# T4' for the second pair: made by GpSimd behind the clearing of b_now, in place of VectorE

**Profile.** The page is one execution under the profiler, slowest core; times in us unless marked ns, Lnnn a source line. Parts: engine busy times, 40 slices in busy tenths (PEclk is TensorE's granted clock), DMA queues, the critical chain, the costliest instruction groups (busy, mean ns, idle before and its releaser), DMA issues.

```text
span 1570.8 us, 35092 instructions
## 1 busy us (share of the span) xinstructions
PE 1554.8 (99%) x9692; PEld 1407.5 (90%) x9692; DVE 986.8 (63%) x1760; ACT 742.7 (47%) x1757; POOL 258.8 (16%) x468
## 2 busy tenths in 40 slices
PE   9899999999999999999999999999999999999998
PEld 7789999999999999999999999999999999999987
DVE  7856656656666666666566565666666665665663
ACT  5544444444444444444444444444444444444443
POOL 3211111111111111111111111111111111111110
PEclk9999999999999999999999999999999999999999
DMA  6333433333333333334333333333333333333332
GB/s 225 106 117 123 131 113 124 129 106 122 127 116 127 121 120 129 115 125 132 106 129 125 110 123 122 120 128 118 123 130 115 123 133 101 126 128 112 126 124 82
DMA packets 96118, 192.91 MB, mean 123 GB/s; under 512 B 18746, under 2 KB 51924, under 8 KB 96108
## 3 DMA queue, kind: packets, MB, share of 16 engines
q1 hardware_dynamic: 96108, 192.80, 37.3%
HBM read 124.46 MB, written 68.27 MB: 123 GB/s over the span
## 4 chain that ended last, share of the span: by engine, by line
PE 96%; DVE 2%; DMA 1%; ACT 1%; SPq 0%; issue 0%; POOL 0%; DVEq 0%; ACTq 0%
PE bank L984 79%; PE bank L1039 11%; PE bank L1041 4%; PE bank L1033 1%; PE bank L994 1%; PE bank L1066 0%; DVE xs L746 0%; DMA raw<-wt_dram 0%; DMA a_raw<-at_dram 0%; DVE g L746 0%; DVE w_narrow L746 0%; DVE raw L746 0%; SPq L276 0%; ACT w_wide L501 0%; DVE w_wide L746 0%
## 5 line engine op out<-in xcount | busy, mean ns | idle before, releaser
L984 PE MATMUL bank<-w_narrow,xs 128*128 128x512 f32 x2268 | 569.6, 391 | 0.0
L984 PEld LDWEIGHTS bank<-w_narrow,xs 128*128 128x128 f32 x2268 | 423.4, 189 | 88.8
L984 PE MATMUL bank<-w_wide,xs 128*128 128x272 f32 x3024 | 395.6, 284 | 0.7 <-DVE kept L749 0.7
L984 PEld LDWEIGHTS bank<-w_wide,xs 128*128 128x128 f32 x3024 | 384.0, 188 | 6.1 <-issue 1.1
L749 DVE TENSOR_TENSOR kept<-bank,kept 128x512 f32<-128x512 f32 x252 | 173.6, 689 | 184.2 <-PE bank L984 180.7
L501 ACT ACTIVATE g<-kept 128x512 fp32r<-128x512 f32 x189 | 119.7, 633 | 253.3 <-DVE kept L749 253.3
L1039 PE MATMUL bank<-g,n_now 128*128 128x512 f32 x768 | 220.9, 395 | 0.7 <-DVE zt L749 0.6
L746 DVE TENSOR_TENSOR g<-kept,g 128x512 fp32r<-128x512 f32 x189 | 131.0, 693 | 126.2 <-ACT g L501 126.2
L984 PE MATMUL bank<-w_first,xs 128*128 128x288 f32 x1512 | 207.5, 288 | 0.0
L984 PEld LDWEIGHTS bank<-w_first,xs 128*128 128x128 f32 x1512 | 196.9, 188 | 0.3 <-issue 0.2
L984 PEld LDWEIGHTS bank<-w_second,xs 128*128 128x128 f32 x1512 | 192.2, 188 | 5.2
(11 more groups left out here) (94 smaller groups left out, 1039.3 us busy)
## 6 DMA issues: line engine op xcount, KB each, us to landing
out_dram<-o_sb SPq DMA_DIRECT2D x128, 512.0 KB, 2.7
x_raw<-xt_dram SPq DMA_DIRECT2D x126, 512.0 KB, 3.5
b_now<-scratch_b SPq DMA_DIRECT2D x512, 64.0 KB
a_raw<-at_dram SPq DMA_DIRECT2D x128, 64.0 KB, 2.2
n_raw<-w_dram SPq DMA_DIRECT2D x128, 64.0 KB, 1.9
raw<-wt_dram SPq DMA_DIRECT2D x4, 512.0 KB, 8.3
zt<-scratch_bias SPq DMA_DIRECT2D x128, 1.5 KB
b_now<-scratch_v SPq DMA_DIRECT2D x128, 12.0 KB
```

Of the source, the lines that this page charges most:

```text
L984: last = nc.tensor.matmul(to, xs[:, i, a, k, :], moving, start=(FIRST[i] and k == 0 and n == 0), stop=(k == KC - 1 and n == 2), skip_group ...
```

**Starting point.**

| | before |
|---|---|
| time, median of 3 runs | 1571.95 us (1571.48 to 1572.81) |
| the profiled execution | 1572.83 us, span 1570.8 us |
| granted TensorE clock | 0.997 |
| PE busy | 1554.8 us (99%) |
| DVE busy | 986.8 us (63%) |
| ACT busy | 742.7 us (47%) |
| POOL busy | 258.8 us (16%) |
| chain that ended last | PE 96%, DVE 2%, DMA 1%, ACT 1% |

**Reference program.**

```python
x = x + einsum('bct,bcd->bdt', x, w[s]) + bias[s][:, :, None]
H = einsum('btd,od->bto', x, W)
xa = einsum('btd,brd->btr', x, A[a]);  delta = einsum('btr,bor->bto', xa, Bm[a]) * scalings[a]
x = x + H + delta   # H and delta both of the x of the first line
```

**Patch.** GpSimd makes both halves of T4' = B21 - B11 (B11 already holds T2' there), each 128 x 1024 elements, behind its clearing of `b_now` and ahead of its work for the second pair. VectorE no longer makes them: the first half stood ahead of `low_w(M_T3)`, the second behind `low_z(0, O_)`.

```diff
@@ gpsimd
             pool.wait_ge(t_ready[1], 2)
             pool.wait_ge(t_ready[2], 2)
             nc.gpsimd.memset(plain(b_now[:, :, :]), 0.0).then_inc(b_cleared, 1)
+
+            pool.wait_ge(w_lo[M_B21], 2)
+            for h in range(2):
+                steps = slice(2 * h, 2 * h + 2)
+                nc.gpsimd.tensor_tensor(B21[:, steps], B21[:, steps], B11[:, steps], ALU.subtract).then_inc(t_ready[3], 1)
             add_identity(1)
             first_low_late(1)
             low_n(1, 0)
@@ vector
             sum34(1)
             low_x(1, 4)
             low_z(0, E_)
-            dve.wait_ge(t_ready[1], 2)
-            make_t(3, B21, B21, B11, 0)
             low_w(M_T3)
             low_x(1, 5)
             dve.wait_ge(z_lo, 1)
             low_x(1, 6)
             low_z(0, O_)
-            make_t(3, B21, B21, B11, 1)
```

**Effect.** Change in run time: +0.15%.

| | before | changed |
|---|---|---|
| time, median of 20 runs each | 1572.08 us (1570.67 to 1573.60) | 1574.32 us (1573.14 to 1575.45) |
| ratio, 95% interval | | 1.0015 [1.0008, 1.0021] |
| the profiled execution | span 1570.8 us | span 1572.8 us, clock 0.998 |

The changed kernel is 2.2 us (0.15%) slower, a small but clear loss. First the waits of TensorE in the second pair, from the changed kernel (engine, line, waited for: us in total, times, longest).

What follows compares the result with a forecast made beforehand. TensorE, busy 99% of the span, was taken to fix almost the whole kernel. Relief -2.1 plus stall +3.2 gave +1.1 us; weighing about -1 us with half hidden made it +0.6 us: 1572.5 us, range 1569.9 to 1575.0 us.

Steps and rivals of the forecast that it cites:

- within 0.2%: Case for the whole kernel's time: it stays within 0.2% (3.1 us) of the kernel before; chance 0.88.
- VectorE loses GpSimd's data time: Right after 42 us: GpSimd's two halves of 1,024 columns cost VectorE 2 x 2.15 = 4.3 us.
- The relief: Before the loop, at TensorE's wait near 76 us: without T4' on VectorE, y comes 2.1 us earlier.
- 1.1 us of slack: At TensorE's third product: operand done at 47.26 us, needed about 48.4 us, so 3.2 us becomes a TensorE stall.
- Half of the disturbance: VectorE's delay after 42 us: if half were hidden, the sum would be about -1 us; weighed in, +0.6 us.
- The strongest way to the other side: At GpSimd's new work: the two engines do not hold each other up, T4' costs VectorE nothing, time 1569.9 us.

**Why the prediction was right in direction and range, and too small in size.**

The prediction was 1572.5 us, range 1569.9 to 1575.0, with "within 0.2%" likeliest. Measured: 1574.32 us, +2.2 us or 0.15% over the kernel before. The main cause is that GpSimd's two subtractions of 1,024 columns hold up VectorE's two-input ops by 2.02 and 2.15 us, and TensorE, which waits for VectorE there, by 4.11 us (4.27 us on the clock of the trace, of which 0.16 us is an earlier difference); behind that only 2.25 us come back, 0.99 us from VectorE's relief and 1.26 us because ScalarE no longer waits for a load of the adapter that came late in the trace before. Adding the same two subtractions to GpSimd, with VectorE still making T4', stretched the same ops by the same amount and cost 3.7 us. With fills of GpSimd in the place of the subtractions, 5.55 us of them, and nobody making T4', none of these ops was longer, and that kernel was 2.2 us faster than before.

- **VectorE loses GpSimd's data time, 2.1 ns a column, 4.3 us in all.** Right. It was read from small ops near 67 us and carried from 64 and 128 columns to 1,024; the trace shows 2.02 + 2.15 = 4.17 us on the two ops, and 4.11 us more than before at the sum of z, counted from the first product of the pair. The Trainium skill, "SBUF — State Buffer", section "SBUF: two separate sides", states that a VectorE op with two SBUF inputs and a GpSimd op that reads SBUF exclude each other for a whole instruction. The traces agree: 0.69 us became 2.71 us beside a subtraction of GpSimd, and stayed 0.69 us beside a fill. A VectorE op of 0.67 us that had begun with GpSimd's first subtraction was not longer, and GpSimd's two took 5.79 us together: if each waits for one such op of VectorE, they come to 2 x (2.15 + 0.69) = 5.68 us, an estimate.
- **The relief brings y forward by 2.1 us.** Right in size against the one trace it was read from: 2.24 us in the trace where nobody makes T4', 2.49 us with fills in GpSimd's place, 4.27 - 2.02 = 2.25 us in the changed kernel. But 1.26 us of it is the load of the adapter, 3.58 us long in that trace. Where both engines made T4' and the load took 1.9 us, the same 1.26 us were gone without any relief. With a fast load the relief would be about 1.0 us, an estimate, and the kernel where nobody makes T4' measured 0.9 us faster than before (interval -2.4 to +0.5 us). It is capped, as was said, by ScalarE's wait for TensorE's third output (2.86 us in the changed kernel), and not by T4'.
- **1.1 us of slack, so that 3.2 us of the 4.3 becomes a stall.** This is the term that was mis-sized: TensorE moved by 4.11 us, all of the disturbance. The slack was read at the third product, from one operand (VectorE done at 47.26 us, needed at 48.4 us). That product also waits for VectorE's next op, the subtraction for `g`, done at 47.87 us, so even there it was 0.5 us and not 1.1. The point behind it has none: TensorE's first output began at 51.30 us in the kernel before, right behind VectorE's sum of z, which started at 50.91 us and took 0.29 us. VectorE's queue runs almost without a gap from the held-up ops to that sum, so whatever slack lies in between is lost again there. Without slack the sum would be -2.1 + 4.3 = +2.2 us. The measured median is +2.24 us, but that it fits so closely is in part luck: between the two traces it is 4.11 - 2.25 = +1.86 us up to y, and the granted clock behind y and the last store shift a trace by several tenths of a us more.
- **Half of the disturbance might be hidden, so +0.6 us and not +1.1.** Wrong: nothing was hidden. From 41.7 to 49.7 us VectorE's ops stand almost without a gap in the timeline before, so there was no idle time into which GpSimd's reads could fall.
- **The strongest way to the other side: T4' costs VectorE nothing, 1569.9 us.** The condition was false. As a price for it, two kernels in which neither engine makes T4' came out at 1570.97 us, and at 1569.71 us with GpSimd's fills. The second looks closer, but about 1.1 us of the difference between the two traces lies behind y, in TensorE's clock and the last store.

Not in the prediction: the load of the adapter that ended the wait before the change took 3.58 us in that trace, up to 2.9 us in the changed kernel, where nothing waited for it, and 1.9 to 2.0 us in four others. A kernel in which GpSimd made only one half was expected 0.9 us slower and measured the same as before (ratio 1.0000, interval 0.9991 to 1.0009, which does not exclude 0.9 us); its load landed early, and the delay of T4' ahead of it did not count. Whether the slow load is usual for the kernel before stays open, as only one trace of it was taken. That execution took 1572.8 us, and 42 of the 51 runs of that kernel were faster, which suggests a fast load in most of them but does not show it.

**What to carry to other kernels.**

In this kernel work moved from VectorE to GpSimd was not free for VectorE, as both read SBUF: count GpSimd's data time (here 2.1 us for 1,024 float32 columns) as time of VectorE, against the 1.2 us that VectorE needs to do it itself, as long as VectorE works without a gap there. Whether it is cheaper where VectorE is idle was not tried. Fills by GpSimd, which read nothing, cost VectorE nothing. And when an in-order queue is delayed, look for slack at every later point where the bottleneck waits for it, since the smallest one counts, not the first. Last, a gain read from one trace can hang on one slow load in it: here 1.26 of 2.25 us did.

**What the runs showed of the hardware that had not been expected.**

That fills of GpSimd do not disturb VectorE's subtractions: 5.55 us of them, beside two-input subtractions of VectorE that kept 0.69 us for 512 columns, and each fill of 2,048 columns took 1.85 us, as the single one ahead of them (1.81 us). That the exclusion costs GpSimd too: its two subtractions took 5.79 us, where the rate of its small ops gives 4.3 us, an estimate; the difference is about two VectorE ops of 0.69 us. And that after a wait of 5.1 us TensorE's granted clock was 0.50 for another 3.0 us in one trace and over 5 us in another, which alone moved the matmul for z that follows 22 us later by up to 1.33 us between the traces, though all run the same program there.
